# A fourth buffer of token rows, later blank stores, and a wait taken out of the expert loop

**Profile.** One profiled execution on the slowest core, in us unless ns is written; L12 is line 12 of the kernel. 1 busy time (PEld: TensorE's weight loads), 2 busy tenths in 40 slices (PEclk: granted clock), 3 DMA queues, 4 the chain that ended last, 5 costly groups with the idle time before them and its releaser, 6 DMA issues.

```text
span 1023.8 us, 16078 instructions
## 1 busy us (share of the span) xinstructions
PE 892.1 (87%) x4924; PEld 766.3 (75%) x4924; DVE 651.5 (64%) x1441; ACT 583.6 (57%) x962; POOL 236.6 (23%) x222
## 2 busy tenths in 40 slices
PE   4655568999999977999999999999999999999455
PEld 3544555988988966888888888888888888888344
DVE  5788786998878862455665566555655665554553
ACT  5777766662444452665666556656665666555233
POOL 2010115550455561011121121111112122111300
PEclk7666697999999967999999999999999999999776
DMA  8998370000221215302320331223123305000099
GB/s 236 243 251 240 125 245 24 23 15 1 96 76 70 69 58 148 82 20 74 82 86 8 91 88 51 73 81 81 34 66 105 86 20 130 5 1 20 12 376 350
DMA packets 58536, 100.88 MB, mean 99 GB/s; under 512 B 6422, under 2 KB 37194, under 8 KB 58344
## 3 DMA queue, kind: packets, MB, share of 16 engines
q1 hardware_dynamic: 38936, 50.91, 17.7%
q0 software_dynamic: 13664, 38.93, 13.4%
q10 hardware_dynamic: 5872, 10.29, 2.6%
HBM read 51.76 MB, written 53.47 MB: 103 GB/s over the span
## 4 chain that ended last, share of the span: by engine, by line
PE 70%; DMA 13%; DVE 6%; issue 5%; ACT 4%; POOL 2%; ACTq 0%; DVEq 0%; POOLq 0%; SPq 0%; PEldq 0%
PE banks L1216 25%; PE banks L1233 25%; DMA work<-in_x 6%; PE banks L1179 3%; PE banks L1058 3%; DMA out_dram<-planar 3%; PE banks L1130 3%; PE banks L1066 3%; PE banks L1200 2%; DMA slot_rows<-ut,slot 2%; PE banks L1249 2%; DVE hi L817 2%; PE banks L1171 2%; POOL slot_rows L450 1%; ACT ut L511 1%
## 5 line engine op out<-in xcount | busy, mean ns | idle before, releaser
L1216 PE MATMUL banks<-x_hl,w_hl 128*128 128x480 f32 x1152 | 288.9, 386 | 0.1
L1233 PE MATMUL banks<-h_hl,w_hl 128*128 128x480 f32 x1152 | 282.2, 380 | 0.0
L981 DVE TENSOR_TENSOR h_hl<-h,h_hl 128x480 fp32r<-128x480 f32 x192 | 125.7, 655 | 218.2 <-ACT h L607 217.8
L1233 PEld LDWEIGHTS banks<-h_hl,w_hl 128*128 128x128 f32 x1152 | 216.3, 188 | 34.9
L606 ACT ACTIVATE h_hl<-banks,b12s 128x480 fp32r<-128x480 f32 x192 | 127.1, 662 | 196.4 <-PE banks L1216 192.7
L1216 PEld LDWEIGHTS banks<-x_hl,w_hl 128*128 128x128 f32 x1152 | 211.0, 188 | 32.4 <-ACT h L607 0.5
L461 POOL DMA_INDIRECT token_y<-y_rows,number x96 | 101.6, 1058 | 475.8 <-DVE y_rows L1006 440.6
L607 ACT ACTIVATE h<-banks,b12s 128x480 f32<-128x480 f32 x192 | 125.4, 653 | 0.0
L450 POOL DMA_INDIRECT slot_rows<-ut,slot x72 | 74.4, 1033 | 85.5 <-DVE slot L940 69.1
L1058 PE MATMUL banks<-ident,work 128*128 128x128 f32 x288 | 51.5, 337 | 39.1 <-DMA work<-in_x 26.2
L1058 PEld LDWEIGHTS banks<-ident,work 128*128 128x128 f32 x288 | 42.5, 177 | 45.2 <-issue 38.3
(11 more groups left out here) (136 smaller groups left out, 1319.5 us busy)
## 6 DMA issues: line engine op xcount, KB each, us to landing
w_raw<-in_w SPq DMA_DIRECT2D x16, 1024.0 KB, 6.1
slot_rows<-ut POOLq DMA_DIRECT2D x8, 1590.0 KB, 14.7
rows<-slot_rows SPq DMA_DIRECT2D x24, 496.9 KB, 8.2
work<-in_x SPq DMA_DIRECT2D x18, 512.0 KB, 7.9
token_y<-ut POOLq DMA_DIRECT2D x6, 1536.0 KB, 6.9
y_in<-token_y SPq DMA_DIRECT2D x18, 512.0 KB, 11.8
out_dram<-planar ACTq DMA_DIRECT2D x18, 512.0 KB, 6.4
ut<-in_inv SPq DMA_DIRECT2D x18, 96.0 KB, 1.9
```

The lines of the kernel that those rows point to most:

```text
L981: dve.tensor_tensor(part[:, 1, :], h32[f % 2][:, :], part[:, 0, :], ALU.subtract).then_inc(h_lo, 1)
L1216: last = pe.matmul(o, w1_hl[b][:, wp, u, f * P:(f + 1) * P], x_hl[m % 2][:, xp, u, :], start=n == 0, stop=n == 5)
L1233: last = pe.matmul(banks[:, 3 + u, 0:STEP], w2_hl[b][:, wp, f, u * P:(u + 1) * P], part[:, hp, :], start=f == 0 and wp + hp == 0, stop=f = ...
```

**Timings so far.**

| | value |
|---|---|
| median of 3 runs | 1025.4 us (1024.3 to 1026.23) |
| the profiled execution, its own time | 1025.56 us |
| its span in the profile | 1023.8 us |
| busy: TensorE, VectorE, ScalarE, GpSimd | 892.1, 651.5, 583.6, 236.6 us |
| x loads (L324), issue to landing, median | 7.9 us for 512 KB; the first took 4.79 us in the chain |
| blank stores L430 and L434, issue to landing, median | 14.7 us for 1590 KB; 6.9 us for 1536 KB |
| loads of the inverse basis (L333), issue to landing, median | 1.9 us for 96 KB |
| ScalarE's rows L511 waiting for scatters to land, 255 to 380 us | 32.1 us in 12 waits |
| data moved, 0 to 113 us and 113 to 152 us | 219 and 243 GB/s |

**Computes.**

```python
FQ = high_pass(fuse);  query = Wq @ FQ + bq              # only the maximum over groups is kept
value = Wv @ fuse + bv
x = x + value * (1 + mask)
u = layernorm(tokens(x))
logits = u @ gate_w + gate_b
idx = argmax(softmax(logits));  prb = softmax(logits)[idx]
pos = running count of idx - 1;  kept = pos < 1440
buf[idx, pos] = u
ybuf = relu(buf @ w1 + b1) @ w2 + b2
out = tokens(x) + ybuf[idx, pos] * (prb * kept)
```

**Modification.**

- The blank stores to the slot table start once x_turned has reached 16 of 18, all eight in a row; those to the result table are issued one by one between the power operations, after those of chunks 1, 3, ... 11.
- The semaphore step_done goes: TensorE no longer waits for its own product at the end of a step, and those that waited for step_done wait for down_done.
- The value stage gets a fourth buffer of token rows and slots (its place was that of hi and lo, which are dead by then). Gate logits and count run one turn later, and TensorE's order within a turn becomes count, first values, gate logits, turn, last values. VectorE does the norm's reciprocal and offset first, then place_0, then the gate's product, and the rest of placing between the routing steps.
- The loops of the value stage are written out on ScalarE, VectorE and GpSimd, and the power loop on GpSimd.

```diff
+UB = 4
-        slot = [... for b in range(3)]
+        slot = [... for b in range(UB)]
+        ut_last = sb("ut_last", [P, CT, ROW], F32, one)
+        u_rows = [ut[:, CT * b:CT * b + CT, :] for b in range(3)] + [ut_last[:, :, :]]
...
             pool.wait_ge(made, MADE)
+            pool.wait_ge(x_turned, NCH - 2)
             for q in range(ROWS // P // BLANK):
-                pool.wait_ge(x_turned, 2 * q + 2)
                 pool.dma_start(slot_rows...[:, q * BLANK:(q + 1) * BLANK, :], blank...).then_inc(blanks, 16)
-            for q in range(NT // BLANK):
-                pool.wait_ge(scaled, 3 * q + 1)
-                pool.dma_start(token_y...[:, q * BLANK:(q + 1) * BLANK, :], blank...).then_inc(blanks, 16)
...
-            pipeline(pool, NCH, 2, [(0, power)])
+            def blank_tokens(k, m, over):
+                if k % 2 == 1 and k // 2 < NT // BLANK:
+                    q = k // 2
+                    pool.dma_start(token_y...[:, q * BLANK:(q + 1) * BLANK, :], blank...).then_inc(blanks, 16)
+
+            unrolled(NCH, 2, [(0, power), (0, blank_tokens)])
...
             def u_normalised(k, m, over):
                 hold(act, shift2_done, k + 1, held)
-                if past(k, 3):
-                    hold(act, scattered[m % 3], over(3) * (16 * CT), held)
-                normalise(k, m % 2, lambda j: ut[:, m % 3 * CT + j, 0:C]).then_inc(u_ready, 1)
+                if past(k, UB):
+                    hold(act, scattered[m % UB], over(UB) * (16 * CT), held)
+                normalise(k, m % 2, lambda j: u_rows[m % UB][:, j, 0:C]).then_inc(u_ready, 1)
...
-            pipeline(dve, NCH, 6, [(5, place_0), (3, x1_inverse), (5, place_1), (3, x1_offset), (5, place_2),
-                                   (5, place_3), (5, first_w1),
-                                   (2, gate_value), (4, route_0), (2, residual), (4, route_1),
+            unrolled(NCH, 12, [(3, x1_inverse), (3, x1_offset), (5, place_0), (5, first_w1),
+                                   (2, gate_value), (5, place_1), (4, route_0), (2, residual), (5, place_2),
+                                   (4, route_1), (5, place_3),
                                    (2, x1_sums), (4, route_2), (2, x1_sum(1)), (4, route_3),
...
-            unrolled(NCH, 6, [(1, value_first), (3, turn_u), (1, value_last), (4, count), (3, gate_logits)])
+            unrolled(NCH, 12, [(5, count), (1, value_first), (4, gate_logits), (3, turn_u), (1, value_last)])
...
                 last.then_inc(down_done, 1)
-                if f == KF - 1:
-                    pe.wait_ge(down_done, g + 1)
-                    pe.sem_inc(step_done, 1)
...
-                dve.wait_ge(step_done, s + 1)
+                dve.wait_ge(down_done, s * KF + KF)
```

More of the change, by code:

```diff
@@ L147, in program @@
                                                   ("top", "idx", "pos", "raw_slot", "over_cap"))
-        slot = [sb(f"slot{b}", [P, CT], I32, one) for b in range(3)]
+        slot = [sb(f"slot{b}", [P, CT], I32, one) for b in range(UB)]
         mv = [sb(f"mv{b}", [P, CT, 2], F32, one) for b in range(2)]
@@ L159, in program @@
         sums_scope.close()
-        hi = [sb(f"hi{b}", [P, KC, CHUNK], F32R, one) for b in range(2)]
-        lo = [sb(f"lo{b}", [P, KC, CHUNK], F32R, one) for b in range(2)]
+        roots_scope = ExitStack()
+        hi = [sb(f"hi{b}", [P, KC, CHUNK], F32R, roots_scope) for b in range(2)]
+        lo = [sb(f"lo{b}", [P, KC, CHUNK], F32R, roots_scope) for b in range(2)]
+        roots_scope.close()
+        ut_last = sb("ut_last", [P, CT, ROW], F32, one)
+        sb("roots_gap", [P, 4 * KC * CHUNK - CT * ROW], F32, one)
         work = [sb(f"work{b}", [P, 1024], F32, one) for b in range(4)]
@@ L280, in program @@
         down_done = sem("down_done")
-        step_done = sem("step_done")
         y0_kept = sem("y0_kept")
@@ L294, in program @@
         basis_loaded = [sem(f"basis_loaded{b}") for b in range(2)]
-        scattered = [sem(f"scattered{b}") for b in range(3)]
+        scattered = [sem(f"scattered{b}") for b in range(UB)]
         rows_loaded = [sem(f"rows_loaded{b}") for b in range(3)]
@@ L355, in _ @@
             sp.wait_ge(logits, NCH)
-            for m in range(3):
-                sp.wait_ge(scattered[m], 16 * CT * NCH // 3)
+            for b in range(UB):
+                sp.wait_ge(scattered[b], 16 * CT * len(range(b, NCH, UB)))
             def load_rows(s, m):
@@ L427, in _ @@
             pool.wait_ge(made, MADE)
+            pool.wait_ge(x_turned, NCH - 2)
             for q in range(ROWS // P // BLANK):
-                pool.wait_ge(x_turned, 2 * q + 2)
                 pool.dma_start(slot_rows.rearrange("(p r) c -> p r c", p=P)[:, q * BLANK:(q + 1) * BLANK, :],
                                blank[:, :, :].broadcast_to([P, BLANK, ROW])).then_inc(blanks, 16)
-            for q in range(NT // BLANK):
-                pool.wait_ge(scaled, 3 * q + 1)
-                pool.dma_start(token_y.rearrange("(p r) c -> p r c", p=P)[:, q * BLANK:(q + 1) * BLANK, :],
-                               blank[:, :, 0:C].broadcast_to([P, BLANK, C])).then_inc(blanks, 16)
             def power(k, m, over):
@@ L441, in power @@
                 pool.tensor_tensor(work[2 + m][:, :], work[m][:, :], im_sq[m][:, :], ALU.add).then_inc(power_ready, 1)
-            pipeline(pool, NCH, 2, [(0, power)])
+            def blank_tokens(k, m, over):
+                if k % 2 == 1 and k // 2 < NT // BLANK:
+                    q = k // 2
+                    pool.dma_start(token_y.rearrange("(p r) c -> p r c", p=P)[:, q * BLANK:(q + 1) * BLANK, :],
+                                   blank[:, :, 0:C].broadcast_to([P, BLANK, C])).then_inc(blanks, 16)
+            unrolled(NCH, 2, [(0, power), (0, blank_tokens)])
             pool.wait_ge(blanks, 16 * BLANKS)
@@ L450, in scatter @@
                     pool.indirect_dma_start(
[L451 to L455, removed]
+                        out=slot_rows[:, :], out_offset=bass.IndirectOffsetOnAxis(slot[m % UB][:, j:j + 1], 0),
+                        in_=u_rows[m % UB][:, j, :], in_offset=None, bounds_check=SLOTS - 1, oob_is_err=False,
+                    ).then_inc(scattered[m % UB], 16)
+            unrolled(NCH, 12, [(5, scatter)])
             def scatter_y(s, m):
@@ L571, in round_w @@
                 if n == 0 and past(e, 2):
-                    hold(act, step_done, (e - 1) * EXPERT_STEPS, held)
+                    hold(act, down_done, (e - 1) * (EXPERT_STEPS * KF), held)
                 if n % W_PARTS == 0:
@@ L586, in x1_deviation @@
                 deviation(k, m % 2, 1, mv2_done, std2_done, rstd2_done)
-            pipeline(act, NCH, 6, [(3, u_normalised), (3, keep_u), (3, first_w1), (2, x1_deviation)])
+            unrolled(NCH, 12, [(3, u_normalised), (3, keep_u), (3, first_w1), (2, x1_deviation)])
             def x_rounded(s, m):
@@ L609, in keep_y0 @@
             def keep_y0(s, m, i):
-                hold(act, step_done, s + 1, held)
+                hold(act, down_done, s * KF + KF, held)
                 if past(s, 1):
@@ L878, in logits_of @@
             def logits_of(m):
-                return ut[:, m % 3 * CT:m % 3 * CT + CT, C:NO]
+                return u_rows[m % UB][:, :, C:NO]
             def route_0(k, m, over):
@@ L936, in place_3 @@
             def place_3(k, m, over):
-                mine = ut[:, m % 3 * CT:m % 3 * CT + CT, NO:ROW]
+                mine = u_rows[m % UB][:, :, NO:ROW]
                 dve.tensor_copy(mine.bitcast(I32), tok_no[:, bass.ds(k * CT, CT)].unsqueeze(2)).then_inc(placed, 1)
                 dve.wait_ge(placed, k * PLACED + 4)
-                dve.scalar_tensor_tensor(slot[m % 3][:, :], raw_slot[:, :], -1.0, over_cap[:, :], ALU.add, ALU.add
+                dve.scalar_tensor_tensor(slot[m % UB][:, :], raw_slot[:, :], -1.0, over_cap[:, :], ALU.add, ALU.add
                                          ).then_inc(placed, 1)
@@ L1160, in turn_u @@
                     pe.wait_ge(u_kept, k)
-                to_planar(4, lambda j: ut[:, m % 3 * CT + j, 0:C]).then_inc(u_turned, 1)
+                to_planar(4, lambda j: u_rows[m % UB][:, j, 0:C]).then_inc(u_turned, 1)
             def gate_logits(k, m, over):
```

**Forecast.** The prediction saw four stages with different limits, among them ScalarE's chain in the turning of x and TensorE in value stage and experts. Gains of 4.5 - 1 + 7 + 6.5 = 17 us gave 1008.4 us, predicted as 1008, between 1001 and 1015.

**Outcome.** The kernel needs nearly the same time, 0.37% less.

The changed kernel takes 1020.04 us (median of 10 runs, 1018.95 to 1021.04) against 1024.1 us of the kernel before (10 runs): a ratio of 0.9963, 95% interval 0.9951 to 0.9974. It is faster by 4 us where 17 were forecast. The interval lies clear of 1, but the gain is under half a per cent.

What follows compares the result with a forecast made beforehand.

Steps and rivals of the forecast that it cites:

- value stage: Value stage: TensorE's own products bound a turn; 12.8 us idle over the stage, of which 7 us taken as gain.
- The fourth buffer: Value stage: removes the waits for scatters, about 3 us in the middle and about 4 us at the end; 7 us taken.
- Turning of x: First stage: without blank stores competing with x loads, seventeen steps of 5.37 us run near 5.13; 4 us, perhaps 5, won.
- the step of 5.13 us: Turning of x: spacing of the last two transposes back, waiting for ScalarE and not a load; taken as what remains.
- Experts: Expert loop: TensorE is the limit and stands 7.2 us in 22 waits for its own product; 6.5 us taken as gain.
- The allowance of 0.7 us: Experts: of 7.2 us of waits only 6.5 us were taken as gain, since a drain may remain somewhere.
- The moved stores: Waves and query: six token stores now fall beside the small basis loads; 1 us of loss allowed.
- The strongest rival of the forecast: Waves and query: six token stores each delay a basis load 6.9 us, 41 us lost, 1048 us; slower by over 0.2%: 0.02.

**Why the prediction was wrong.**

The forecast was 1008 us (1001 to 1015), and 1020.04 was measured. It added four terms. By the stages of the two profiles the value stage came out 23 us worse than its term, and the other three together 11 us better.

**The main cause: in the value stage, not 7 us won but 16 lost.** The forecast took the turn as bounded by TensorE's own products, since in the kernel before TensorE was busy for all of 28.00 us, and counted only the waits that the fourth buffer takes away. This is the step that failed: it didn't follow the new orders through a turn. In them TensorE takes the count (the running count of tokens per expert), two value tiles and the gate logits, in that order; VectorE can route the tokens only when the gate logits are there; and the next count waits for the last of the routing. This closes a loop of 4.2 us on TensorE and 3.9 us on VectorE; in the order of before the same loop held 2.2 and 3.7 us, less than a turn. The turn went from 6.96 to 8.19 us at a granted clock of 1.00, and the stage from 146.0 to 162.0 us. The two value tiles, which need nothing of this loop, stand in it only because they are queued behind the count. With the count moved behind them, and nothing else, the turn was 6.96 us again and the kernel took 1003.07 us; with all of the change but that of the value stage it took 1006.0 (both beside 1026.82 us of the kernel before on their chip).

That ready work stands behind a waiting instruction is seen in the trace of the changed kernel: TensorE stood still for 1.12 us ahead of the count at 299.26 us, with the value tiles, whose banks VectorE had finished reading at 292.91 us, right behind it. The Trainium skill, page "Perfetto Trace Analysis", section "Sequencer Loop", says that the sequencer pushes engine instructions into a queue and that an engine instruction waits for its semaphores. The trace agrees with that, by its 1.12 us.

**The fourth buffer: 7 us, right in mechanism and total, not in its parts.** With the orders and lags of before kept, the kernel with the fourth buffer took 997.66 us and the one with three buffers 1006.0; the value stage fell by 6.6 us, and in a stretch of 85 us TensorE had no gap where it had 3.8 us of them. The forecast had 3 us in the middle and 4 at the end of the stage; the turns show about 4.7 and 1.9, so that the total fits is in part luck. But this gain was taken over into a stage whose order had been changed as well, and there it did not come.

**Placing behind the gate's product: not priced at all.** With placing put ahead again the kernel took 1012.67 us: the turn fell by 0.26 us, as four small operations left the routing leg, and 3.4 us came at the end of the stage, where the last scatter starts 4.8 us after its slot is known and not 8.1.

**Turning of x: 4 to 5 us forecast, 11.6 won.** The forecast let the blank stores leave, so that no step waits for a load, and took 5.13 us as the step that remains. The first half held: x loads land in a median of 3.7 us and not 7.9, and TensorE's waits that ended with a load fell from 26.2 to 7.7 us. But its waits for ScalarE rose from 21.3 to 36.4 us, and over the seventeen steps its idle time fell by only 2.6 us, its busy time by 9.0 (53.1 to 44.1 us for the same products). What was mis-sized is the step of 5.13 us: it was read from two steps in which the transposes took 1.97 us for eight. That is TensorE at the lower of its two clock levels (1.2 GHz). Without the load waits many groups of eight take 1.09 us, at the upper one (2.4 GHz). In the middle of the stage a step that begins with a slow group takes 5.28 us (27.95 to 33.23 us), one that begins with a fast group 4.41 us (66.56 to 70.97 us), and the difference of 0.87 us is that of the two groups. The granted clock over the seventeen steps rose from 0.63 to 0.78, and the mean step was 4.69 us. In all five kernels with the later stores this stage ends between 94.0 and 95.9 us, against 105.6; that the clock rose because the waits for loads went is likely, but no run changed one without the other.

The Trainium skill, page "TensorE: Matmul & The Clock Gate", Part 1, says that a clock gate lets through half of the pulses of TensorE's clock or all of them. The trace agrees: 1.97 us against 1.09 for the same eight transposes.

**Experts: 6.5 us forecast, 9.2 won.** The wait for its own product stood in the waits with 7.2 us, and after the change that row is gone: TensorE's idle time in the loop fell by 6.9 us, from 563.0 - 553.7 = 9.3 to 553.7 - 551.3 = 2.4 us. The allowance of 0.7 us for a drain that might remain was not needed. The other 2.4 us lie in TensorE's busy time, which fell from 553.7 to 551.3 us for the same products. Ends of TensorE's work are modelled in the profile; why its busy time fell was not taken apart and stays open. So does the share of the other half of this change, that ScalarE and VectorE now wait for the product itself and no longer for TensorE's signal after its wait: both were always changed together.

**The moved stores: 1 us of loss allowed, none seen.** From the turning of x to the value stage it takes 145.4 us against 146.2 before. The basis loads landed in a median of 2.1 us against 1.9. The strongest rival of the forecast, that these stores would hold up the basis loads and through them the query chain for 41 us, did not come about.

**What to carry to other kernels.**

An engine that is busy for all of a stretch shows what bounds the turn in the present order only. Before an order is changed, follow each loop that crosses two engines (who must finish in this turn before whom in the next) and add up everything that stands between in both queues, also work that has nothing to do with the loop. In this kernel it paid to put what waits for another engine behind work that is ready, and what another engine waits for (the slots of the scatters) early; a buffer that takes waits away should be tried with the old order first. And when a floor is read from a few steps, look whether they ran at the clock that the engine will have once the waits are gone.

**What the runs showed of the hardware.**

Eight blank stores of 1590 KB in one burst landed in a median of 35.2 us instead of 14.7, and cost nothing that shows: the burst was issued from 74.9 us on and ran under the last steps of the turning and the stage of the sums, to about 133 us, at about 240 GB/s. The 1242 KB load of the forward basis, issued 1.1 us ahead of the burst, landed in 8.2 us (8.4 before). Taking TensorE's wait for its own product out of the expert loop, 0.33 us each in the profile, gave 0.38 us per step (9.2 us over 24 steps).
